# A gated block: rounding with its maximum inside the addition and subtraction, scales negative, all token quantization on VectorE, the last tile quantized and turned by halves

**Profile.** One profiled execution on the slowest core, in us unless ns is written; L12 is line 12 of the kernel. 1 busy time (PEld: TensorE's weight loads), 2 busy tenths in 40 slices (PEclk: granted clock), 3 DMA queues, 4 the chain that ended last, 5 costly groups with the idle time before them and its releaser, 6 DMA issues. The chain is left out here.

```text
span 1422.1 us, 34688 instructions
## 1 busy us (share of the span) xinstructions
PE 1256.6 (88%) x12166; PEld 1049.5 (74%) x12166; DVE 965.8 (68%) x2002; ACT 759.1 (53%) x1371; POOL 650.5 (46%) x587
## 2 busy tenths in 40 slices
PE   5799999999998688459997899999999998766787
PEld 3688888888887457348884688888888886545455
DVE  5577777777777466455506677777777776666995
ACT  2577777777776111012233677777777775123111
POOL 2556656656654214043332566566566553325110
PEclk9999999999999885569998899999999999979899
DMA  6777777776764130525537677777767763100000
GB/s 199 181 202 185 179 195 179 186 199 176 182 173 115 48 48 3 188 85 172 192 105 212 178 202 177 194 184 184 196 177 184 205 150 73 35 1 3 0 8 23
DMA packets 106723, 198.31 MB, mean 139 GB/s; under 512 B 43661, under 2 KB 63790, under 8 KB 106640
## 3 DMA queue, kind: packets, MB, share of 16 engines
q1 hardware_dynamic: 105104, 193.32, 51.6%
q0 software_dynamic: 1536, 3.88, 0.9%
HBM read 88.26 MB, written 10.62 MB: 70 GB/s over the span
## 5 line engine op out<-in xcount | busy, mean ns | idle before, releaser
L844 POOL TENSOR_SCALAR cross_prob<-cross_prob,cross_inverse 128x1024 f32<-128x1024 f32 x256 | 288.8, 1128 | 342.9 <-DVE cross_inverse L593 342.9
L771 ACT ACTIVATE cross_prob<-cross_negated,cross_negmax 128x1024 f32<-128x1024 f32 x256 | 294.9, 1152 | 148.0 <-DVE cross_negmax L585 147.7
L585 DVE CUSTOM_DVE_ANT_0 cross_negated<-cross_scores,cross_bias 128x1024 f32<-128x1024 f32 x256 | 313.6, 1225 | 29.9 <-PE cross_scores L476 12.5
L489 PE MATMUL cross_turn<-ident,cross_prob 128*128 128x128 f32 x2048 | 269.8, 274 | 16.6 <-POOL cross_prob L844 12.6
L489 PEld LDWEIGHTS cross_turn<-ident,cross_prob 128*128 128x128 f32 x2048 | 239.5, 141 | 57.1 <-POOL cross_prob L844 16.8
L780 ACT COPY cross_probT<-cross_turn 128x512 f32<-128x512 f32 x256 | 149.6, 584 | 65.6 <-PE cross_turn L489 64.6
L476 PE MATMUL cross_scores<-cross_keys,cross_qbd 96*128 96x512 f32 x512 | 169.1, 412 | 12.6 <-POOL cross_qbd L836 12.6
L601 DVE COPY cross_probT<-cross_turn 128x512 f32<-128x512 f32 x256 | 175.6, 686 | 5.5 <-PE cross_turn L489 5.5
L824 POOL TENSOR_TENSOR cross_ctx_lo<-cross_raw,cross_ctx_hi 128x512 fp32r<-128x512 f32 x120 | 156.0, 1302 | 26.4 <-ACT cross_ctx_hi L747 26.4
L419 PE MATMUL cross_out<-cross_wv_hi,cross_ctx_lo 128*128 128x256 f32 x488 | 147.4, 302 | 0.0
L421 PE MATMUL cross_out<-cross_wv_hi,cross_ctx_hi 128*128 128x256 f32 x488 | 137.4, 282 | 0.0
(11 more groups left out here) (268 smaller groups left out, 2032.6 us busy)
## 6 DMA issues: line engine op xcount, KB each, us to landing
cross_keys<-cross_key_hi SPq DMA_DIRECT2D x512, 128.0 KB, 2.3
cross_raw<-in_ctxT SPq DMA_DIRECT2D x32, 1024.0 KB, 5.6
cross_keys<-cross_key_lo SPq DMA_DIRECT2D x256, 128.0 KB, 2.4
cross_bias<-bias_rows SPq DMA_DIRECT2D x32, 512.0 KB, 3.6
up_sb<-in_moe_w SPq DMA_DIRECT2D x8, 1024.0 KB, 9.4
down_sb<-in_moe_w SPq DMA_DIRECT2D x8, 1024.0 KB, 11.3
cross_stacked_q<-q_rows SPq DMA_DIRECT2D x90, 64.0 KB, 2.0
q_rows<-cross_negated SPq DMA_DIRECT2D x8, 256.0 KB, 2.4
```

Source lines behind the costliest of these rows:

```text
L489: last = pe.transpose(ps_t[part][:, k * P:(k + 1) * P], prob[n % 2][:, kt * P:(kt + 1) * P], ident)
L585: dve.tensor_tensor_reduce(negated[n % 2], ps_s[n % 2][:, :], bias_sb[par][:, :], -1.0, 3.0e38, ALU.add, ALU.min, negmax[:, n % 2:n % 2 + ...
L771: act.activation(prob[n % 2][:, :], negated[n % 2], ACT.Exp, bias=negmax[:, n % 2:n % 2 + 1], scale=-1.0, accum_out=total[:, n % 2:n % 2 + ...
L844: pool.tensor_scalar(prob[n % 2][:, :], prob[n % 2][:, :], inverse[:, n % 2:n % 2 + 1], 1.0, ALU.mult, ALU.mult).then_inc(prob_ready, 1)
```

**Timings so far.**

| what | value |
|---|---|
| median of 3 runs | 1426.91 us (1422.26 to 1429.8) |
| the profiled execution: its own time | 1423.87 us |
| its span | 1422.1 us |
| mean granted TensorE clock | 0.928 |
| busy share PE / PEld / DVE / ACT / POOL | 88% / 74% / 68% / 53% / 46% |
| first projection of the gated block | 1307.9 us from the span's start |
| last addition of a residual | starts at 1419.52 us |

**Computes.**

```python
GRID = [0.0, 0.5, 1.0, 1.5, 2.0, 3.0, 4.0, 6.0]
MID = [0.25, 0.75, 1.25, 1.75, 2.5, 3.5, 5.0]

def fp4_quant_dequant(x):
    xb = x.reshape(shape[:-1] + (shape[-1] // 16, 16))
    scale = maximum(max(abs(xb), axis=-1, keepdims=True) / 6.0, 1e-12)
    xn = xb / scale
    return (GRID[searchsorted(MID, abs(xn))] * sign(xn) * scale).reshape(shape)

def fp4_linear(x, w):
    return einsum('bsk,nk->bsn', fp4_quant_dequant(x), fp4_quant_dequant(w))

gate = fp4_linear(x, w_gate)      # x is 1024 tokens x 256, w_gate 704 x 256
y = fp4_linear(x, w_up)
h = silu(gate) * y                # 1024 x 704
x = x + fp4_linear(h, w_down)     # x on the right side layer-normalized first
```

**Modification.** The scales are negative: the peak is multiplied by -1/6 and bounded by -1e-12. The factor just below one, which had an instruction of its own, is now inside the division as the scalar of a scalar-tensor-tensor operation. The bits of the step come from one AND and OR; the maximum, which had an instruction with a multiplication, is inside the addition and again inside the subtraction, both now scalar-tensor-tensor. The subtraction is the other way round; the quantized tokens come out with their sign changed, and SiLU takes its input times -1. So a quantization has seven instructions on VectorE where it had nine. All quantization of tokens is on VectorE; GpSimd has none. The halves of a tile are 384 and 320 columns, the transposes lie in two banks, and turns and copies go by these halves. At the end the turn of a tile stands before the down product of the tile before it, and the last tile is quantized by halves, with the addition of tile 4's residual inside its second half.

```diff
-    EXPONENT = 0x7F800000
-    LAST_PLACE = 1.5 * 2.0 ** 22
+    EXPONENT = 0x40800000
+    PLACE = 0x0B400000
+    TWO = 1.5 * 2.0 ** 22
     NUDGE = 1.0 - 2.0 ** -22
...
-    def scales(self, dve, c, x, n=None):
-        at = slice(0, (n or self.width) // HD)
-        c.link(dve.tensor_reduce(self.peak[:, at], self.by_block(x), AX, ALU.max, apply_absolute_value=True))
-        c.link(dve.tensor_scalar(self.scale[:, at], self.peak[:, at], 1.0 / 6.0, 1e-12, ALU.mult, ALU.max))
-        c.link(dve.reciprocal(self.inverse[:, at], self.scale[:, at]))
-        return dve.tensor_scalar(self.inverse[:, at], self.inverse[:, at], self.NUDGE, None, ALU.mult)
-    def divide(self, eng, x, n=None):
-        n = n or self.width
-        return eng.tensor_tensor(self.by_block(self.v[:, 0:n]), self.by_block(x), self.wide(self.inverse, slice(0, n // HD)), ALU.mult)
-    def round(self, dve, c, power, total, n=None):
-        n = n or self.width
-        v, power, total = self.v[:, 0:n], power[:, 0:n], total[:, 0:n]
-        c.link(dve.tensor_scalar(power.bitcast(U32), v.bitcast(U32), self.EXPONENT, None, ALU.bitwise_and))
-        c.link(dve.tensor_scalar(power, power, 1.0, self.LAST_PLACE, ALU.max, ALU.mult))
-        c.link(dve.tensor_tensor(total, v, power, ALU.add))
-        return dve.tensor_tensor(v, total, power, ALU.subtract)
-    def multiply(self, eng, out, n=None):
-        n = n or self.width
-        return eng.tensor_tensor(self.by_block(out), self.by_block(self.v[:, 0:n]), self.wide(self.scale, slice(0, n // HD)), ALU.mult)
+    def blocks_of(self, at):
+        return slice(at.start // HD, at.stop // HD)
+    def scales(self, dve, c, x, at):
+        b = self.blocks_of(at)
+        c.link(dve.tensor_reduce(self.peak[:, b], self.by_block(x), AX, ALU.max, apply_absolute_value=True))
+        c.link(dve.tensor_scalar(self.scale[:, b], self.peak[:, b], -1.0 / 6.0, -1e-12, ALU.mult, ALU.min))
+        return dve.reciprocal(self.inverse[:, b], self.scale[:, b])
+    def divide(self, dve, x, at):
+        return dve.scalar_tensor_tensor(out=self.by_block(self.v[:, at]), in0=self.by_block(x), scalar=self.NUDGE,
+                                        in1=self.wide(self.inverse, self.blocks_of(at)), op0=ALU.mult, op1=ALU.mult)
+    def round(self, dve, c, step, total, at):
+        v, step, total = self.v[:, at], step[:, at], total[:, at]
+        c.link(dve.tensor_scalar(step.bitcast(U32), v.bitcast(U32), self.EXPONENT, self.PLACE, ALU.bitwise_and, ALU.bitwise_or))
+        c.link(dve.scalar_tensor_tensor(out=total, in0=step, scalar=self.TWO, in1=v, op0=ALU.max, op1=ALU.add))
+        return dve.scalar_tensor_tensor(out=v, in0=step, scalar=self.TWO, in1=total, op0=ALU.max, op1=ALU.subtract)
+    def multiply(self, eng, out, at):
+        return eng.tensor_tensor(self.by_block(out), self.by_block(self.v[:, at]), self.wide(self.scale, self.blocks_of(at)), ALU.mult)
...
         psum = lambda n, s: ctx.enter_context(nc.psum_tensor(f"{tag}_{n}", s, F32))
-        HW = GU // 2
         KC = -(-GU // P)
+        halves = (slice(0, 3 * P), slice(3 * P, GU))
         tails = [(c, min(P, GU - c * P)) for c in range(KC)]
+        chunks = (tails[0:3], tails[3:])
         groups = [(0, 1), (1, 2), (2, 4), (4, 6), (6, 8)]
         HIDDEN = 4
...
-        ps_g = [psum(f"g{i}", [P, HW]) for i in range(2)]
-        ps_u = [psum(f"u{i}", [P, HW]) for i in range(2)]
-        ps_t, ps_y, ps_x = psum("t", [P, 8, P]), psum("y", [P, D]), psum("x", [P, G, 2 * P])
-        ps_p = [ps_t[:, 4 * i:4 * i + 2, :].rearrange("p c q -> p (c q)") for i in range(2)]
+        ps_g = [psum(f"g{i}", [P, 3 * P]) for i in range(2)]
+        ps_u = [psum(f"u{i}", [P, 3 * P]) for i in range(2)]
+        ps_t = [psum(f"t{h}", [P, 3, P]) for h in range(2)]
+        ps_y, ps_x = psum("y", [P, D]), psum("x", [P, G, 2 * P])
+        ps_p = [ps_t[i][:, 0:2, :].rearrange("p c q -> p (c q)") for i in range(2)]
...
                 a, b = groups[k]
-                if k < 2:
-                    pe.wait_ge(tokens_quantized_v, k + 1)
-                else:
-                    pe.wait_ge(tokens_quantized_p, k - 1)
+                pe.wait_ge(tokens_quantized, k + 1)
                 if k:
                     pe.wait_ge(tokens_copied, k)
                 for g in range(G):
                         for k in range(G):
-                            last = pe.matmul(banks[c][:, :], xqT[:, k, i * P:(i + 1) * P],
-                                             gate_upT[:, k, at + c * HW:at + (c + 1) * HW],
+                            last = pe.matmul(banks[c][:, 0:halves[c].stop - halves[c].start], xqT[:, k, i * P:(i + 1) * P],
+                                             gate_upT[:, k, at + halves[c].start:at + halves[c].stop],
                                              start=(k == 0), stop=(k == G - 1))
                         last.then_inc(what, 1)
-            def turn(i):
-                pe.wait_ge(quantized, i + 1)
+            def turn(i, h):
+                if i < NT - 1:
+                    pe.wait_ge(quantized, i + 1)
+                else:
+                    pe.wait_ge(last_quantized, h + 1)
                 if i:
-                    pe.wait_ge(turn_copied, i)
+                    pe.wait_ge(turn_copied, 2 * i + h - 1)
                 else:
                     pe.wait_ge(joined, NT)
-                for c, m in tails:
-                    last = pe.transpose(ps_t[0:m, c, :], hidden[i % HIDDEN][:, c * P:c * P + m], ident)
+                for c, m in chunks[h]:
+                    last = pe.transpose(ps_t[h][0:m, c - 3 * h, :], hidden[i % HIDDEN][:, c * P:c * P + m], ident)
                 last.then_inc(turned, 1)
             def down(i):
-                pe.wait_ge(turn_copied, i + 1)
                 if i:
                     pe.wait_ge(added, i)
-                for c, m in tails:
-                    last = pe.matmul(ps_y[:, :], hiddenT[i % 2][0:m, c, :], downT[0:m, c, :],
-                                     start=(c == 0), stop=(c == KC - 1))
+                for h in range(2):
+                    pe.wait_ge(turn_copied, 2 * i + h + 1)
+                    for c, m in chunks[h]:
+                        last = pe.matmul(ps_y[:, :], hiddenT[i % 2][0:m, c, :], downT[0:m, c, :],
+                                         start=(c == 0), stop=(c == KC - 1))
                 last.then_inc(down_ready, 1)
             for i in range(4):
...
                 if i >= 3:
                     down(i - 3)
                 if i in (3, 5):
                     turn_tokens(group_of[i] + 1)
-            down(NT - 3)
-            turn(NT - 2)
-            down(NT - 2)
-            turn(NT - 1)
+            for i in range(NT - 2, NT):
+                for h in range(2):
+                    turn(i, h)
+                down(i - 1)
             down(NT - 1)
...
                         act.wait_ge(gated, 2 * i - 3 + c)
-                    act.activation(gate[i % 2][:, c * HW:(c + 1) * HW], ps_g[c][:, :], ACT.Silu).then_inc(silu_done, 1)
-            def copy_turn(i):
-                act.wait_ge(turned, i + 1)
+                    act.activation(gate[i % 2][:, halves[c]], ps_g[c][:, 0:halves[c].stop - halves[c].start], ACT.Silu, scale=-1.0
+                                   ).then_inc(silu_done, 1)
+            def copy_turn(i, h):
+                act.wait_ge(turned, 2 * i + h + 1)
                 if i >= 2:
                     act.wait_ge(down_ready, i - 1)
-                act.copy(hiddenT[i % 2][:, 0:KC - 1, :], ps_t[:, 0:KC - 1, :])
-                m = tails[-1][1]
-                act.copy(hiddenT[i % 2][0:m, KC - 1, :], ps_t[0:m, KC - 1, :]).then_inc(turn_copied, 1)
+                whole = [c for c, m in chunks[h] if m == P]
+                last = act.copy(hiddenT[i % 2][:, whole[0]:whole[-1] + 1, :], ps_t[h][:, 0:len(whole), :])
+                c, m = chunks[h][-1]
+                if m < P:
+                    last = act.copy(hiddenT[i % 2][0:m, c, :], ps_t[h][0:m, len(whole), :])
+                last.then_inc(turn_copied, 1)
...
-            def quantize_tile(i):
+            def quantize_tokens(k):
                 c.wait()
-                part = xn[:, i, :]
-                c.link(tq.scales(dve, c, part, D))
-                c.link(tq.divide(dve, part, D))
-                c.link(tq.round(dve, c, tpower, ttotal, D))
-                tq.multiply(dve, part, D).then_inc(tokens_quantized_v, 1)
-            def token_scales(k):
-                c.wait()
-                if k == 2:
-                    dve.wait_ge(tokens_quantized_v, 2)
-                else:
-                    dve.wait_ge(tokens_quantized_p, k - 2)
-                tq.scales(dve, c, flat(xn[:, groups[k][0]:groups[k][1], :])).then_inc(tokens_scaled, 1)
-            def token_round(k):
-                dve.wait_ge(tokens_divided, k - 1)
-                if k == 2:
-                    dve.wait_ge(tokens_quantized_v, 2)
-                else:
```

(112 more changed lines are left out.)

**Outcome.** Change in run time: -0.59%.

The change made the kernel faster: 1418.7 us median (1413.35 to 1421.77, 10 runs) against 1426.48 (1422.26 to 1430.7, 10 runs). The ratio is 0.9941, with a 95% interval from 0.9924 to 0.9959, so the gain is 7.8 us by the medians and between 5.8 and 10.8 by the interval.

What follows compares the result with a forecast made beforehand. The prediction took VectorE to bound the gated block until its last tile. A gain of 4.2 us ahead of that tile and 5.1 in the tail, together 9.3, gave 1417.6 us, between 1412.5 and 1422.5.

Steps and rivals of the forecast that it cites:

- VectorE bounds the block up to its last tile: Gated block until its last tile: VectorE limits the time, busy 9.52 of 10 us in the middle against TensorE's 7.26.
- The folded passes would cost 0.05 us each, 1.8 us in all: Twelve quantizations: three scalar-tensor-tensor passes in each take 0.05 us more than tensor-tensor ones, 1.8 us lost.
- The passes moved from GpSimd would cost 4.2 us: Token groups: three divisions and three multiplications leaving GpSimd cost 0.69 us each, 4.2 us in all.
- The wait of VectorE at the first tile, 1.5 us, would be filled: First tile: token work moved ahead of tile 0 fills about 1.5 us in which VectorE waited for the first products.
- The sum ahead of the last tile, 4.2 us: Gated block ahead of the last tile: savings less added costs let the last tile start about 4.2 us earlier.
- The residual inside the last quantization would save 1.8 us of idle time and half of the 2.0 us that the slow product cost: Tail: the residual inside the second half cuts TensorE's idle 4.30 us to 2.5 and perhaps recovers half the slow product's 2.0.
- the term for the clock: Tail: perhaps half of the 2.0 us lost when the down product took 5.08 us against 3.05 is saved.
- The turns and waits for copies that leave the path would give 2.3 us: Tail: tile 6's turn and two 0.94 us copy waits leave the path, an exposed addition comes in: 2.3 us saved.

**Why the prediction was right in its total, and where it was not.**

The forecast was 1417.6 us, 9.3 less than before, with 4.2 ahead of the last tile and 5.1 behind it. The measured median was 1418.7, a gain of 7.8 us over all; in the traces the gated block lost 9.77, 3.6 ahead of the last tile's product and 6.2 behind it.

**The main cause.** Two gains of about the same size, nearly independent of each other: the residual of tile 4 added inside the last tile's quantization, with the new order around it, and the two instructions fewer in each quantization. With the new tail and the halves alone the block lost 5.56 us of its 112.03. With the shorter rounding alone it lost 4.22. The sum is 9.78, and the whole change lost 9.77. The change also moved the token groups' divisions and multiplications from GpSimd to VectorE; with these back on GpSimd the block was 0.74 us shorter still, so that part cost a little, and without it the two gains together (10.51) are worth 0.73 more than their sum.

**VectorE bounds the block up to its last tile: right.** With the nine-instruction rounding put back into the change, the last tile's product came 9.48 us later. Seven tiles account for 7 x (0.527 + 0.186 + 2 gaps of 0.03) = 5.4 us, the token groups 3.2 (1.8 ahead of tile 0, 0.7 each ahead of tiles 2 and 4, as the products' starts show), and 0.9 is in longer waits at tile 6. There the longer quantization alone would have shortened VectorE's wait by 0.77 us, but TensorE's clock made it 1.64 longer: the down product ahead of tile 6 waited 3.01 us for a residual and took 4.69 us at a granted clock of 0.64, against 1.59 us and 3.05 at full clock in the change. Without that the longer rounding would have cost about 7.8 us (an estimate: 9.48 - 1.64). The Trainium skill, "VectorE: DVE Perf Modes", section "Rules for kernel authors", says to keep the number of VectorE operations small and not to mind the semaphores; the traces agree, with gaps of about 0.03 us behind each wait.

**The folded passes would cost 0.05 us each, 1.8 us in all: wrong, they cost nothing.** The term was read from a scalar-tensor-tensor pass of another part of the kernel (742 ns on 512 columns), which reads PSUM and writes another type (which of the two makes it longer no run shows). From SBUF to SBUF the pass took 692 ns on 512 columns and 892 on 704, against 693 and 891 to 893 for the plain tensor-tensor. The Trainium skill, "Vector Engine (DVE) Microarchitecture Reference", section "Points that are easy to get wrong", says that such an operation with two sources in SBUF that are not bf16 halves the throughput; here it did not, and the measurement decides.

**The passes moved from GpSimd would cost 4.2 us: about right as VectorE's time, wrong as time of the path.** Four kernels, all with the new tail, show when the last tile's product started:

| | rounding of nine instructions (long) | rounding of seven (short) |
|---|---|---|
| token groups partly on GpSimd | 88.06 | 83.93 |
| all on VectorE | 94.16 | 84.68 |

With the passes on VectorE its busy time up to the last tile's product is 4.43 us more with the long rounding and 3.63 more with the short one (there the division on GpSimd needs three small instructions on VectorE, which go with it). The path is 6.1 us longer with the long rounding and 0.75 with the short one. The 6.1 hold the 1.64 us of the slow product just named; the rest, 4.5, is near the busy time. With the short rounding and GpSimd's help, VectorE waited 4.9 us in total ahead of its products (4.5 for TensorE), against 1.8 with all token work on VectorE. Where VectorE comes early, TensorE's products end the wait, and the time saved on VectorE no longer shows. The same holds for the rounding: 9.5 us with all token work on VectorE, 4.1 with a part of it on GpSimd.

**The wait of VectorE at the first tile, 1.5 us, would be filled: half right.** It is gone (1.38 us before). But VectorE now waits 0.24 and 1.60 us at tile 6, since the down product ahead of that tile's gate and up products waits 1.59 us for a residual that VectorE adds behind a whole quantization. The path then runs over TensorE, as the timeline after the change shows:

```profile
1375.83 3.05 PE L1780 MATMUL gated_y<-downT,gated_hiddenT 128*128 128x256 f32 x12 [1.59 <-DVE x L1919]
...
1379.50 0.59 ACT L1833 COPY gated_xqT<-gated_x 128x512 f32<-128x512 f32 x1 [4.66 <-PE gated_x L1746]
...
1380.14 1.56 PE L1756 MATMUL gated_g<-gate_upT,gated_xqT 128*128 128x384 f32 x4 [0.67 <-ACT gated_xqT L1833]
...
1385.23 0.49 DVE L1888 TENSOR_TENSOR gated_hidden<-gated_gate,gated_u 128x320 f32<-128x320 f32 x1 [1.60 <-PE gated_u L1756]
```

It looks like the fault that the change mended in the tail, three tiles earlier, but no kernel moved this addition. With the divisions and multiplications back on GpSimd the same down product did not wait for a residual at all, and VectorE still waited 0.39 and 1.60 us at tile 6:

```profile
1375.66 2.95 PE L1785 MATMUL gated_y<-downT,gated_hiddenT 128*128 128x256 f32 x12
```

So what an earlier addition would be worth there is open.

**The sum ahead of the last tile, 4.2 us: near, by errors that cancel.** VectorE's busy time was forecast to fall by 2.0 us (8.0 of instructions that go, less 4.2 for the moved passes and 1.8 for the folded ones) and its idle time by 2.2 (1.5 of waiting and 0.7 of gaps). The busy time fell by 3.45 (81.22 to 77.77), mostly because folding was free, and the idle time by only 0.17 (7.08 to 6.91), because the new wait of 1.84 us at tile 6 took the place of the old one. That the two misses left 3.6 us was luck.

**The residual inside the last quantization would save 1.8 us of idle time and half of the 2.0 us that the slow product cost: right, but the term for the clock was half of what it gave.** From the last tile's product to the start of tile 5's down product the time fell from 8.61 to 6.92 us, 1.7 less. The product itself fell from 5.08 to 3.05, all of the 2.0; this is why the part behind the last tile's product lost 6.2 us and not 5.1. With this one addition put back behind the quantization, TensorE idled 2.82 us instead of 1.01 (the forecast had 2.5; the turn of tile 6, 0.88 us, now stands in front of this wait), the granted clock in the product's stretch was 0.63, and the block grew by 3.45 us: 1.81 of idle time and 1.64 of clock.

**The turns and waits for copies that leave the path would give 2.3 us: right.** From the end of tile 5's down product to the end of the block it was 10.04 us before and 7.61 after, 2.4 less.

**What stays open.** The median fell by 7.8 us and the block by 9.77; the interval of the ratio holds both. The time ahead of the block is not the same in the traces (its first projection starts between 1306.86 and 1312.94 us in kernels whose code ahead of it is the same), and the reason is not known. The steps of less than about 5 us rest on one trace of each kernel.

**What to carry to other kernels.**

Price an instruction that leaves the bounding engine at its full time, but only up to where the other engine takes over: the same 4.2 us of passes cost 6.1 us beside a long rounding (1.6 of it by TensorE's clock) and 0.75 beside a short one. A short operation on which another engine waits, such as the addition that frees an accumulator's bank, belongs inside the long chain of the last tile and not behind it: moving one addition of 0.42 us was worth 3.45 us here, almost half of it because TensorE kept its clock. Take the price of a fused pass from rows with the same memories and types, not only the same operation and width.

**What the runs showed of the hardware.**

- A pass of the bits with AND and OR on 704 columns took 527 ns, as the pass with AND alone had, while the passes with two tensors took 893. The Trainium skill, "VectorE: DVE Perf Modes", section "The perf-mode tier table", puts fp32 tensor-scalar at two elements in a cycle and tensor-tensor at one; the trace agrees by these durations.
- TensorE's product of twelve matmuls took 3.05 us, at a granted clock of 1.00, after it had stood idle for 1.01 us (in the change), 2.60 (the same with the longer rounding) and 2.61 (the kernel before with the new tail alone). After 2.82, 3.01 and 3.39 us it took 4.69, after 3.52 us 5.43, after 4.30 us 5.08, with a mean granted clock between 0.54 and 0.64 in these stretches, so between the levels of 1.2 and 2.4 GHz.
- VectorE was slower beside GpSimd. In the timeline after the change, GpSimd adds rows from 1313.67 on for 3.18 us:

```profile
1313.67 3.18 POOL L1961 TENSOR_TENSOR x<-x,self_row 128x256 f32<-128x256 f32 x4
...
1314.70 0.70 DVE L1682 TENSOR_SCALAR gated_tpower<-gated_gated_tq_v 128x256 uint32<-128x256 uint32 x1
1315.44 0.83 DVE L1683 SCALAR_TENSOR_TENSOR gated_ttotal<-gated_tpower,gated_gated_tq_v 128x256 f32<-128x256 f32 x1
1316.30 0.83 DVE L1684 SCALAR_TENSOR_TENSOR gated_gated_tq_v<-gated_tpower,gated_ttotal 128x256 f32<-128x256 f32 x1
...
1319.36 0.29 DVE L1682 TENSOR_SCALAR gated_tpower<-gated_gated_tq_v 128x256 uint32<-128x256 uint32 x1
1319.69 0.43 DVE L1683 SCALAR_TENSOR_TENSOR gated_ttotal<-gated_tpower,gated_gated_tq_v 128x256 f32<-128x256 f32 x1
```

The same pass took 0.83 us beside it and 0.43 alone, and the bit pass 0.70 and 0.29. The Trainium skill, "GPSIMD Engine Reference", section "Key points", says that the two engines share their interfaces to SBUF, with contention for VectorE instructions that have two inputs in SBUF or run in a mode with two ports; the trace agrees.
